# The last gate/up product right behind the one in front of it, the last two experts interleaved on VectorE, and the first root on GpSimd one operation earlier

### What does this kernel compute?

```python
# x: (1, 1024, 256) float32; 32 query heads of 8, 8 key/value heads; 16 experts, 4 chosen for each token
q, k, v = x @ wq, x @ wk, x @ wv                      # rotary tables on q and k
scores  = einsum('bqhd,bkhd->bhqk', q, k) / sqrt(8)   # causal, window of 64 keys behind
attn    = softmax(where(allowed, scores, -inf))
x = layernorm(x + (attn @ v) @ wo)

logits = x @ router_weight.T + router_bias
top_val, top_idx = top_k(logits, 4)
router_scores = zeros_like(logits).at[t, top_idx].set(softmax(top_val))
gate_up = einsum('th,ehd->etd', x, gate_up_proj) + gate_up_proj_bias[:, None, :]   # all 16 experts
gate, up = minimum(gate_up[..., ::2], 7.0), clip(gate_up[..., 1::2], -7.0, 7.0)
glu = gate * sigmoid(1.702 * gate)
out = einsum('etd,edh->eth', (up + 1.0) * glu, down_proj) + down_proj_bias[:, None, :]
out = (out * router_scores.T[:, :, None]).sum(axis=0)
return layernorm(x + out)
```

### What was edited?

On TensorE the gate/up product of expert 15 is moved to right behind that of expert 14; the turn of 13 and the down product of 12, which stood between or ahead of it, come behind it, and the turn of 15 and the product with `down_b` move ahead of the down product of 14. VectorE interleaves its work on experts 14 and 15: `hid` of 14 comes between the gate bias of 15 and the bound of its gate, and the bias and the bound of the up half of 15 follow that. ScalarE's copies of `hid_t` go along with the new order. On GpSimd the root that makes `rstd` moves from behind the rounding of the sixth expert's weights to ahead of it.

```diff
@@ -527,17 +527,22 @@
             add_input()
             pe.wait_ge(s["scores_ready"], 1)
             pe.transpose(b_scores, scores[:, :], ident).then_inc(s["scores_transposed"], 1)
-            for e in range(GU, E):
+            for e in range(GU, E - 1):
                 for d in turned_before(e):
                     transpose_hidden(d)
                 gate_up(e)
-                for d in turned_before(e):
-                    down(d)
-
+                if e < E - 2:
+                    for d in turned_before(e):
+                        down(d)
+
+            gate_up(E - 1)
+            transpose_hidden(E - 3)
+            down(E - 4)
+            down(E - 3)
             transpose_hidden(E - 2)
+            add_down_bias()
+            transpose_hidden(E - 1)
             down(E - 2)
-            transpose_hidden(E - 1)
-            add_down_bias()
             down(E - 1)
 
         @block.scalar
@@ -679,11 +684,12 @@
             act.wait_ge(s["scores_transposed"], 1)
             act.activation(scores_t[:, :], b_scores, ACT.Copy).then_inc(s["scores_t_ready"], 1)
             for e in range(1, E):
-                for d in copied_before(e) if e < E - 1 else (E - 2,):
+                for d in copied_before(e) if e < E - 2 else (E - 3,) if e == E - 1 else ():
                     copy_hidden(d)
                 glu(e)
                 if HIGH_POOL + HIGH_EARLY <= e + HIGH_LEAD < E:
                     up_high(e + HIGH_LEAD)
+            copy_hidden(E - 2)
             copy_hidden(E - 1)
 
         @block.vector
@@ -823,7 +829,7 @@
                 dve.scalar_tensor_tensor(hid[k][:, :], up1[k][:, :], scores[:, e:e + 1], b_glu, ALU.mult, ALU.mult
                                          ).then_inc(s["hid_ready"], 1)
 
-            def add_bias(e):
+            def add_gate_bias(e):
                 dve.wait_ge(s["gu_done"], e + 1)
                 if e in BIAS_ACT:
                     dve.wait_ge(s["bias_made_act"], BIAS_ACT.index(e) + 1)
@@ -833,10 +839,16 @@
                     dve.wait_ge(bias_in[e // BIAS_GROUP], 16)
                 b = b_gu[e % GU]
                 dve.scalar_tensor_tensor(b[:, 0:D], b[:, 0:D], rstd[:, :], bias[:, e % BIAS_RING, 0:D], ALU.mult, ALU.add).then_inc(s["gate_biased"], 1)
+
+            def add_up_bias(e):
+                b = b_gu[e % GU]
+                dve.scalar_tensor_tensor(b[:, D:2 * D], b[:, D:2 * D], rstd[:, :], bias[:, e % BIAS_RING, D:2 * D], ALU.mult, ALU.add).then_inc(s["up_biased"], 1)
+
+            def add_bias(e):
+                add_gate_bias(e)
                 if 1 <= e < AHEAD:
                     hidden(e - 1)
-
-                dve.scalar_tensor_tensor(b[:, D:2 * D], b[:, D:2 * D], rstd[:, :], bias[:, e % BIAS_RING, D:2 * D], ALU.mult, ALU.add).then_inc(s["up_biased"], 1)
+                add_up_bias(e)
 
             def bound_gate(e):
                 if e >= 2:
@@ -892,10 +904,16 @@
                               ).then_inc(s["scores_ready"], 1)
 
             dve.wait_ge(s["scores_ready"], 1)
-            for e in range(1, E):
+            for e in range(1, E - 1):
                 bounded(e)
-                if e >= AHEAD - 1:
+                if AHEAD - 1 <= e < E - 2:
                     hidden(e)
+            add_gate_bias(E - 1)
+            hidden(E - 2)
+            bound_gate(E - 1)
+            add_up_bias(E - 1)
+            bound_up(E - 1)
+            hidden(E - 1)
 
             dve.wait_ge(s["down_done"], E)
             layer_norm(b_acc[:, 0:C], y_stats, y_mv, y_rstd, y_out, ("y_stats_ready", "y_mv_ready", "y_rstd_ready", "y_out_ready"))
@@ -951,13 +969,12 @@
                 pool.tensor_tensor(up_lo[e][:, :, :], w_up[e][:, :, :], up_hi[e][:, :, :].bitcast(F32),
                                    ALU.subtract).then_inc(s["up_split"], 1)
 
-            for e in range(HIGH_POOL):
-                up_high(e)
-                if e < ROOT_AT:
-                    up_low(e)
-            pool.wait_ge(s["var_eps_ready"], 1)
-            pool.tensor_tensor(rstd[:, :], var_eps[:, 0:1], c_minus_half, ALU.pow).then_inc(s["rstd_ready"], 1)
-            for e in range(ROOT_AT, E):
+            for e in range(E):
+                if e == ROOT_AT:
+                    pool.wait_ge(s["var_eps_ready"], 1)
+                    pool.tensor_tensor(rstd[:, :], var_eps[:, 0:1], c_minus_half, ALU.pow).then_inc(s["rstd_ready"], 1)
+                if e < HIGH_POOL:
+                    up_high(e)
                 up_low(e)
             pool.wait_ge(s["y_mv_ready"], 1)
             pool.tensor_tensor(var_eps[:, 1:2], y_mv[:, 1:2], c_eps, ALU.add).then_inc(s["y_var_eps_ready"], 1)
```

### What does the profiler show before the change?

One profiled execution on the slowest core, in us unless ns is written; L12 is line 12 of the kernel. 1 busy time (PEld: TensorE's weight loads), 2 busy tenths in 40 slices (PEclk: granted clock), 3 DMA queues, 4 the chain that ended last, 5 costly groups with the idle time before them and its releaser, 6 DMA issues.

```text
span 77.5 us, 1350 instructions; the slowest of 8 cores (75.5 to 77.5 us)
## 1 busy us (share of the span) xinstructions
PE 68.0 (88%) x379; PEld 50.8 (66%) x379; DVE 54.6 (70%) x143; ACT 42.9 (55%) x137; POOL 53.5 (69%) x52
## 2 busy tenths in 40 slices
PE   3998874999989999998999999999999999979500
PEld 1367652866547578785888888888888888856300
DVE  5308868699898272499999959988488877892320
ACT  4303668999799355696388788782743033313000
POOL 7990199999999999999929999999994000000030
PEclk9999999999999999998888999999999999999997
DMA  0747989999999999899999979989897100000001
GB/s 0 226 99 213 216 285 279 352 354 288 329 362 294 314 195 216 307 375 232 233 312 355 355 256 340 303 290 357 284 390 273 61 4 0 0 0 0 0 0 68
DMA packets 6470, 17.08 MB, mean 220 GB/s; under 512 B 768, under 2 KB 1296, under 8 KB 6464
## 3 DMA queue, kind: packets, MB, share of 16 engines
q1 hardware_dynamic: 6224, 16.76, 70.3%
q10 hardware_dynamic: 240, 0.25, 1.1%
HBM read 16.84 MB, written 0.16 MB: 219 GB/s over the span
## 4 chain that ended last, share of the span: by engine, by line
PE 47%; POOL 35%; issue 7%; DVE 6%; POOLq 1%; ACT 1%; DVEq 0%
PE bank L481 22%; PE bank L509 19%; POOL up_lo L951 15%; POOL up_hi L944 8%; PE bank L502 5%; POOL bias_split L937 2%; POOL v_slots L920 1%; POOL bias_rows L932 1%; POOL bias_split L935 1%; POOLq L80 1%; DVE gate L807 1%; POOL rstd L959 1%; POOL cen L918 1%; POOL bias_rows L909 1%; DVE bank L835 1%
## 5 line engine op out<-in xcount | busy, mean ns | idle before, releaser
L951 POOL TENSOR_TENSOR up_lo<-w_up,up_hi 128x1024 fp32r<-128x1024 f32 x16 | 37.7, 2380 | 1.8 <-ACT up_hi L547 1.4
L509 PE MATMUL bank<-w_dn,hid_t 128*128 128x256 f32 x64 | 16.7, 389 | 0.5 <-ACT hid_t L667 0.5
L509 PEld LDWEIGHTS bank<-w_dn,hid_t 128*128 128x128 f32 x64 | 12.2, 193 | 3.2 <-ACT hid_t L667 1.2
L667 ACT ACTIVATE hid_t<-bank 128x256 f32<-128x256 f32 x16 | 5.9, 384 | 14.5 <-PE bank L502 14.5
L609 ACT ACTIVATE probs<-bank,neg_max 128x128 f32<-128x128 f32 x32 | 11.2, 391 | 0.3 <-DVE neg_max L746 0.3
L481 PE MATMUL bank<-up_hi,zT_hi 128*128 128x512 f32 x32 | 11.4, 436 | 0.0
L823 DVE SCALAR_TENSOR_TENSOR hid<-up,scores,bank 128x256 f32<-128x256 f32 x16 | 7.7, 479 | 4.5 <-DVE up L853 2.4
L547 ACT ACTIVATE up_hi<-w_up 128x1024 fp32r<-128x1024 f32 x10 | 10.5, 1050 | 0.3 <-DMA w_up<-in_w_up 0.3
L481 PE MATMUL bank<-up_lo,zT_hi 128*128 128x512 f32 x32 | 10.3, 404 | 0.0
L481 PE MATMUL bank<-up_hi,zT_lo 128*128 128x512 f32 x32 | 10.2, 401 | 0.0
L963 POOL TENSOR_TENSOR var_eps<-y_mv,root_consts 128x1 f32<-128x1 f32 x1 | 0.2, 190 | 14.5 <-DVE y_mv L803 14.5
(11 more groups left out here) (127 smaller groups left out, 103.7 us busy)
## 6 DMA issues: line engine op xcount, KB each, us to landing
w_up<-in_w_up SPq DMA_DIRECT2D x16, 512.0 KB, 14.5
w_dn<-in_w_dn SPq DMA_DIRECT2D x16, 256.0 KB, 16.1
bias<-bias_kept SPq DMA_DIRECT2D x6, 512.0 KB, 17.6
w_q<-in_w_q SPq DMA_DIRECT2D x1, 256.0 KB, 3.8
w_o_t<-in_w_o_t SPq DMA_DIRECT2D x1, 256.0 KB, 4.4
xT<-in_x_t SPq DMA_DIRECT2D x1, 192.0 KB, 3.4
kv_tab<-in_kv_tab ACTq DMA_DIRECT2D x1, 152.0 KB, 3.6
late_tab<-in_late_tab SPq DMA_DIRECT2D x1, 152.0 KB, 4.8
```

The costliest lines, as they stand in the source:

```text
L509: m = pe.matmul(b_acc[:, 0:C], hid_t[e % 2][:, c, :], w_dn[e][:, c, :], start=False, stop=e == E - 1 and c == CC - 1)
L951: pool.tensor_tensor(up_lo[e][:, :, :], w_up[e][:, :, :], up_hi[e][:, :, :].bitcast(F32), ALU.subtract).then_inc(s["up_split"], 1)
```

### How fast was the old version?

| what | value |
|---|---|
| time, median of 3 | 80.14 us (79.95 to 81.01) |
| profiled execution | 79.32 us, span of its slowest core (core 7) 77.5 us |
| spans of the cores | 75.5 to 77.5 us, mean granted clock 0.975 to 0.994 |
| busy TensorE / VectorE / GpSimd / ScalarE | 68.0 / 54.6 / 53.5 / 42.9 us |
| bias on one half (L835, L839), 32 times | 488 and 485 ns each |
| bound of one half (L846, L853), 32 times | 415 and 414 ns each |
| gelu (L660) / `hid` (L823) / copy to `hid_t` (L667) | 386 / 479 / 384 ns each |
| one GpSimd rounding (L944) / subtraction (L951) | 1,039 / 2,380 ns each |
| turn (L502), from one step of the chain to the next, from 47 us on | 0.22 us |
| gate/up product (L481), the same | 1.40 us (1.58 us at 36 to 41 us) |
| down product (L509), the same | 0.86 us |

### Did it help?

Faster: a run takes 1.3% less time than it did.

The changed kernel took 79.67 us (median of 20 executions, 78.21 to 85.33) against 80.20 us for the kernel before (median of 20). The ratio is 0.9866, with a 95% interval of 0.9832 to 0.9900: 80.14 us become 79.07 us, forecast were 79.0. The ratio leaves out slow executions, mostly those more than 1.5% above the fastest of their kernel, and with the changed kernel that is 14 of the 20, the profiled one of 79.82 us among them, so the medians of all stand closer together, at 0.993, and the profile isn't shorter than the one before.

A forecast was written before the change was run, and what follows sets the result against it. The prediction took TensorE as the limit from 36.07 to 69.3 us; gains of 0.5 us at the start and 0.6 us at the end took 80.14 to 79.0 us, range 78.4 to 79.8.

The forecast's parts named there:

- The root, forecast 0.5 us: Start of the TensorE-bound stretch: root ahead of GpSimd's rounding moves TensorE's first turn from 36.07 to about 35.55 us, gaining 0.5 us.
- GpSimd's low parts of the weights: GpSimd after the root: low parts come about 0.4 us later, costing nothing; expert 8's is ready at 42.6, its product starts 48.4.
- The end, forecast 0.6 us: Last experts: product of 15 ends 1.08 us earlier, last hidden rows near 69.95 instead of 70.59 us; gain 0.6 us.
- Both add up, since TensorE has no slack between: TensorE between start and end: no slack, so the gains sum, 0.5 + 0.6 = 1.1 us.
- The strongest rival: TensorE's lower granted clock at 34 to 41 us lasts longer without its pause, ending at 80.3 us; no separate chance given.

### Why was the prediction right?

**The main cause.** The kernel got 1.3% faster (ratio 0.9866, 0.9832 to 0.9900) because two losses on the path went: the root's wait behind a rounding, and, at the end, work of TensorE that stood ahead of the last gate/up product together with VectorE's waits for the last gelus. With TensorE's new order for the last experts and VectorE's interleaving, the stretch from the first turn to the statistics of the last layer norm fell from 36.14 to 35.44 us, on every core that had the full granted clock and lost nothing to late weights. And with the root ahead of the rounding, TensorE's first turn came 5.11 to 5.48 us behind the start of the operation that writes `var_eps`, where it had been up to 6.27 us (6.45 and 6.48 us in two other kernels with the root in its old place). Each part alone made the kernel faster: the root 0.9922 (0.9885 to 0.9958), the order of the last experts 0.9874 (0.9820 to 0.9929).

These two stretches carry the account, and not the nearness of 79.07 to 79.0 us, which is partly luck: over all executions the median fell by 0.53 us here (80.20 to 79.67) and by 1.45 us in a second comparison of the same two kernels (79.82 to 78.37).

**The root, forecast 0.5 us.** It was worked out on the slowest core: `var_eps` there at 30.55 us, the root at 31.18 behind a rounding, and TensorE able to use only 0.5 us of that since its product of `z` and its turn of the scores come first. The mechanism and the size hold for that core's kind: 5.67 us became 5.11 us, a gain of 0.56, and TensorE no longer waits in front of the turn. But it isn't a constant. On three of the eight cores before, the root waited for `var_eps` anyway, or hardly followed it, and there the change brings nothing (5.12 or 5.13 us already); on core 5 it stood 1.39 us behind, at 6.27 us. It pays where it counts: in the three profiled executions with the root behind the rounding, the core that ended last had its first turn 0.56, 1.34 and 1.37 us later than 5.11 us. Half a microsecond was the measured case of one core, and it lay near what the root alone brought (0.9922 of 79.39 us is 0.62 us less).

**What the root's place gives away.** The forecast said that GpSimd's low parts of the weights come about 0.4 us later from then on, at no cost, since that of expert 8 is ready at 42.6 us and its product starts at 48.4 (48.13 in the trace, which leaves the argument as it is). The sixth did come later (32.32 instead of 31.71 us, on the slowest cores), but the ninth did not: its subtraction started at 39.65 us instead of 40.22, because that one is released by ScalarE's rounding, and ScalarE had moved up along with `rstd`. Where GpSimd is ahead of the attention, it now idles in front of the root, up to 1.91 us in the changed kernel, and the rounding stands behind that wait. No product of TensorE waited for a low part on any core of the eight kernels traced.

**The end, forecast 0.6 us.** It measured 0.70 us. The gate/up product of expert 15 moved up by a turn and a down product as forecast, and the path then ran through VectorE's two experts to the last turn, as forecast. The mis-sized term is VectorE's work on experts 14 and 15: the forecast had the last `hid` end at 69.95 us, 4.15 us behind VectorE's first operation on expert 14 (65.80 us in the profile before), and these ten operations measured 4.03 us, from 66.87 to 70.90 us on core 6. The last turn and both down products follow directly, and the statistics start 2.26 us behind the last `hid` (before, 2.19 us). With VectorE working on the two experts one after the other the stretch was 35.72 us, so 0.42 us of the gain are TensorE's order, and 0.28 us are the interleaving, which fills the two waits of 0.18 us that VectorE otherwise has ahead of the last two `hid`.

**"Both add up, since TensorE has no slack between."** By the durations they would make 0.56 + 0.70 = 1.26 us, and the ratio says 1.07 us (0.80 to 1.35). So the two parts may have added up in full. But the step's reason, no slack on TensorE between them, held only where no weight was late. In between, the changed kernel's first profiled execution lost up to 2.2 us on one core to something that the prediction didn't name: weights that arrive late. ScalarE waited 5.7 us in all for them on that core, with the copy of the hidden rows queued behind, and TensorE waited up to 1.4 us at once for that copy; the stretch took 37.61 us there instead of 35.44. It isn't a property of the change alone. In a second run of the changed kernel seven of eight cores showed the plain stretch and the eighth lost 0.15 us, and with 2 MB of loads left out all eight were plain. Whether an earlier TensorE makes late weights more likely is open: with the root alone moved, no core lost anything to them, and waits of over 2 us for the weights stood on 8 of 24 cores in the three traces that had the root and TensorE's order both moved, with all the loads, and on one of 24 in the three others with all the loads, where they cost nothing. That is suggestive, but three executions against three can't show it, and the intervals of the times are too wide to say how much is lost between the parts and the whole.

**The strongest rival didn't come.** It was the lower granted clock, about 0.82 of 2.4 GHz, that two cores of the kernel before had between 34 and 42 us, at 0.57 and 0.76 us of the stretch. The rival was that it comes for longer once TensorE loses its pause ahead of the first turn. No core of the changed kernel had it in that stretch in either of its two profiled executions, nor had any core of the other five kernels profiled, those with the pause among them. Within the kernel before, core 6 had the lower clock without any pause, core 5 paused 0.58 us at full clock, and on core 7 the clock had fallen before its pause. So the pause and the lower clock don't go together in these traces, and what brings the lower clock stays open. That it stayed away from the changed kernel can't be put down to the change. The Trainium skill, page "TensorE: Matmul & The Clock Gate", section "Seeing it yourself", names a limiter that takes a whole die to 13/16 of the clock; the 0.81 that both cores show in each microsecond from 35 to 42 us is that figure, but the trace agrees only in part, since two cores of a die showed it and the other two stood at 1.00.

### What carries over to other kernels?

A long operation ahead of a short one that many wait for costs a different amount on every core, here between nothing and 1.37 us, and the core that ends last is likely one that drew a long wait; so move the short one ahead even if the average core gains little, and read the lag between producer and consumer on every core, not only on the one of the page. At the end of a pipeline pull the last big product ahead of work that is only due later, and let the engine behind it fill one item's wait with the next item's first step. And when the time of whole executions is noisy, cut a core's time at events that all cores share: one stretch here repeated to 0.02 us and showed 0.70 us from one profile of each kernel, where the whole time left an interval of 0.55 us.

### What did the runs show of the hardware?

From the first turn to the last statistics, the cores of the changed kernel that lose nothing to a load agree to 0.02 us (35.43 to 35.45 us), while the part before it differs by 1.5 us between the cores of one execution (`var_eps` from 29.54 to 31.03 us, with 2 MB of loads left out). And a load that is late at ScalarE costs by what stands behind the operation that waits for it: on the cores of the changed kernel where the longest of ScalarE's waits for a weight was 1.6 or 1.7 us, the stretch grew by 0.07 and 0.15 us, with 2.0 us by 0.46 us, and where three waits of up to 2.3 to 2.9 us came together (4.6 to 5.7 us in all), by 1.3 to 2.2 us. The sum of an engine's waits alone doesn't tell the cost: one wait of 2.0 us cost more than three of 3.4 us in all (0.15 us), and three of 3.1 us in all cost nothing on a core of the changed kernel with VectorE's old order, where the longest was 1.5 us.

Two cores of one die stood at a granted clock of 0.81 of 2.4 GHz from 35 to 42 us while the other two of that die stood at 1.00, and in seven other profiled executions no core had it in that stretch.
